# Row statistics by way of DRAM in place of TensorE transposes, with nine row sums on ScalarE and idle transposes

**Profile.** How to read it: one execution, slowest core, us unless ns; L and a number is a source line. 1 busy time by engine, 2 the same in 40 slices (tenths; PEclk the granted TensorE clock), 3 DMA queues, 4 the chain that set the end, 5 groups by cost and what they waited for, 6 DMA issues and landing times.

```text
span 423.6 us, 6111 instructions
## 1 busy us (share of the span) xinstructions
PE 413.8 (98%) x1857; PEld 336.3 (79%) x1857; DVE 379.4 (90%) x580; ACT 239.9 (57%) x427; POOL 74.3 (18%) x73
## 2 busy tenths in 40 slices
...
GB/s 288 424 416 161 63 356 264 296 221 290 220 279 198 275 333 366 335 310 295 351 219 224 200 131 268 226 304 351 334 295 360 342 132 140 173 205 129 240 227 195
DMA packets 45280, 110.51 MB, mean 261 GB/s; under 512 B 4928, under 2 KB 6208, under 8 KB 44480
## 3 DMA queue, kind: packets, MB, share of 16 engines
...
## 4 chain that ended last, share of the span: by engine, by line
PE 92%; DVE 3%; DMA 1%; issue 1%; ACT 0%; DVEq 0%
PE psA L1015 29%; PE psA L1017 28%; PE psA L1016 28%; PE psA L1114 4%; DMA a_raw<-in_up_dram 1%; PE psM L1052 1%; PE psM L1061 1%; PE psM L1068 0%; DVE cst L1519 0%; DVE cst L1513 0%; DVE temp L1418 0%; DVE cnt L1344 0%; PE psA L1052 0%; DVE cst L1499 0%; ACT a_raw L1246 0%
## 5 line engine op out<-in xcount | busy, mean ns | idle before, releaser
L1015 PE MATMUL psA<-b_hi,a_hi 128*128 128x512 f32 (+1 forms) x444 | 173.1, 390 | 0.1
L1017 PE MATMUL psA<-b_hi,a_lo 128*128 128x512 f32 (+1 forms) x444 | 172.1, 388 | 0.0
L1016 PE MATMUL psA<-b_lo,a_hi 128*128 128x512 f32 (+1 forms) x444 | 172.0, 387 | 0.0
L1015 PEld LDWEIGHTS psA<-b_hi,a_hi 128*128 128x128 f32 x444 | 83.4, 188 | 17.6 <-issue 0.8
L1017 PEld LDWEIGHTS psA<-b_hi,a_lo 128*128 128x128 f32 x444 | 83.4, 188 | 17.3
L1016 PEld LDWEIGHTS psA<-b_lo,a_hi 128*128 128x128 f32 x444 | 83.4, 188 | 16.5
L1398 DVE TENSOR_TENSOR b_lo<-b_raw,b_hi 128x512 fp32r<-128x512 f32 (+2 forms) x78 | 58.7, 783 | 1.3 <-ACT b_hi L1239 1.1
L1239 ACT ACTIVATE b_hi<-b_raw 128x512 fp32r<-128x512 f32 (+2 forms) x66 | 44.8, 716 | 22.8 <-DVE b_raw L1408 6.7
L1283 ACT ACTIVATE snaps<-psA 128x512 f32<-128x512 f32 x39 | 22.9, 591 | 43.8 <-PE psA L1017 43.8
L1225 ACT ACTIVATE a_hi<-s_raw 128x512 fp32r<-128x512 f32 x52 | 31.1, 623 | 21.2 <-DVE s_raw L1389 21.1
L1398 DVE TENSOR_TENSOR a_lo<-s_raw,a_hi 128x512 fp32r<-128x512 f32 x52 | 36.9, 722 | 0.6 <-ACT a_hi L1225 0.4
...
## 6 DMA issues: line engine op xcount, KB each, us to landing
...
```

The lines of the kernel that those rows point to most:

```text
L1015: nc.tensor.matmul(ps, l_hi, r_hi, start=first, stop=False, skip_group_check=True)
L1016: nc.tensor.matmul(ps, l_hi, r_lo, start=False, stop=False, skip_group_check=True)
L1017: return nc.tensor.matmul(ps, l_lo, r_hi, start=False, stop=over, skip_group_check=True)
```

**Old kernel.**

| what | value |
|---|---|
| time, 3 runs | 426.97 us median (424.79 to 427.93) |
| profiled execution | 425.27 us, span 423.6 us |
| TensorE busy | 413.8 us (98%) |
| VectorE busy | 379.4 us (90%) |
| ScalarE busy | 239.9 us (57%) |
| GpSimd busy | 74.3 us (18%) |
| chain that ended last | TensorE 92%, VectorE 3%, DMA 1% |
| TensorE's waits that the waits view names | 5.4 us in all, the longest 1.6 us |
| mean DMA rate | 261 GB/s |

**Computes.**

```python
xn = layernorm(x)                                  # x: (2, 1024, 1024), over the last axis
# attention part: weight masked in 32x32 blocks
s = einsum('bsk,nk->bsn', xn, w_masked) + bias
# ffn part: base plus eight LoRA experts, mixed by a softmax over the mean row
q = einsum('bi,ki->bk', xn.mean(axis=1), Wq)
coeffs = softmax(q @ lora_keys.T / sqrt(128))
base = einsum('bsi,oi->bso', xn, W_org)
h = einsum('bsi,eir->bser', xn, lora_down)
delta = einsum('be,bser,ero->bso', coeffs, h, lora_up)
out = x + s * silu(base + delta)
```

**Change tried.**

- BA becomes a DMA that stores the statistics of tile t (128 rows of two values) to `stat_dram`; BC becomes a DMA that loads them back, broadcast to all partitions. Both are on SP's queue. The BP transposes, their PSUM banks and ScalarE's two copies per tile go.
- Tiles 2, 3, 5, 7, 8, 9, 10, 11 and 12 have their row sum (R) on ScalarE, in eight activations of 128 columns with an accumulator; the other seven stay on VectorE.
- Z steps, of four idle transposes each, stand between the first steps of TensorE (Z0 to Z6).
- The order of the steps is new on every engine, the work in each being the same.

```diff
+IDLE = 4
 ORDER:
   SP
-    LX2 LX0 LM0 LW0.0 LX1 LW0.1 LM1 LX3 LW1.0 LW1.1 LM2 LW2.0 LI LX4 LM3 LK LW3.0 LX5 LY RS1 RS0 LX6 LX8 RS2 ST2
...
+    LX1 LX0 LM0 LW0.0 LX2 LW0.1 LM1 LX3 LW1.0 LW1.1 LM3 LM2 LK LW2.0 LY LX4 LI LX5 RS2 LW3.0 ST3 RS1 LX6 RS3 LT6
+    RS0 BA6 LX8 BC6 LX10 BA8 LT7 ST7 LX7 BC8 ST6 RS4 ST2 LX9 BA7 LX12 BA10 BC7 ST14 LT8 ST13 LX11 RS5 BA9 ST12
...
   TensorE
-    TX0.0 CP0 TX0.1 P0 TX1.0 TX1.1 TX2.0 CP1 P1 TX2.1 P2 P3 CP2 TX3.0 P4 TX3.1 P5 P6 K CP3 P7 TX4.0 TX4.1 P8 P9
-    P10 P11 TX5.0 TX5.1 P12 P13 P14 P15 P16 BP6 BP7 P17 P18 P19 P20 BP8 P21 P22 BP9 P23 P24 BP10 BP11 P25 P26
...
+    Z0 Z1 Z2 TX0.0 Z3 Z4 CP0 TX0.1 Z5 Z6 P0 TX1.0 TX1.1 CP1 TX2.0 TX2.1 P1 P2 TX3.0 CP3 P3 CP2 TX3.1 P4 K P5
+    TX4.0 TX4.1 P6 P7 P8 P9 P10 TX5.0 P11 TX5.1 P12 P13 P14 P15 P16 P17 P18 P19 P20 P21 P22 P23 P24 P25 P26 P27
...
   VectorE
-    SN0 SN2 CA0.1 CB0 CM0 W0.0 W0.1 W0.2 SN1 LN1.0 CB1 CM1 V0 SN3 W1.1 VB0.0.1 V2 VB0.0.3 R1 VB0.1.0 VB0.0.0 CB2
...
+    SN1 SN0 LN0.0 CA0.1 CB0 CM0 SN2 W0.2 LN1.1 W0.3 LN2.0 V4 VB0.0.0 CB1 LN2.1 CM1 SN3 V0 V2 CA3.1 VB0.1.0 LN3.0
...
   GpSimd
-    SR0 LN0.0 SR2 LN0.1 LN2.0 LN2.1 W0.3 SR1 LN1.1 W1.0 SR3 LN3.1 LN3.0 W2.0 SR4 LN4.0 LN4.1 SR5 XR6 LN5.1
...
+    SR1 LN1.0 SR0 LN0.1 W0.0 W0.1 SR2 W1.0 W1.1 SR3 W2.0 SR4 LN4.1 XR6 SR5 LN5.1 LN5.0 XR8 XR7 XR10 XR9 S3.1
...
+    stat_dram = nc.dram_tensor("stat_dram", [NT, P, 2], F32, kind="Internal").ap()
-        bcst, _ = at("bcst", [P, 2, 2, P], F32, r2_at)
-        bc, _ = at("bc", [P, 2, 2, P], F32, r2_at + H * 4)
+        bc, _ = at("bc", [P, 2, P, 2], F32, r2_at + H * 4)
+        unused, _ = at("unused", [P, 4, P], F32, r2_at)
...
+                elif kind == "BA":          # SP
+                    t = st[1]
+                    sp.wait_ge(pool_rstd, rstd_num[(t,)] + 1)
+                    sp.dma_start(stat_dram[t], stat[:, t % 2, :]).then_inc(stat_stored[t % 2], 16)
+                elif kind == "BC":          # SP
+                    t = st[1]
+                    sp.wait_ge(stat_stored[t % 2], 16 * nth_x(t))
+                    if t - 2 >= 2 * WFIRST:
+                        wait_rows(sp, t - 2)
+                    sp.dma_start(bc[:, t % 2, :, :].rearrange("p r s -> p (r s)"),
+                                 stat_dram[t].rearrange("(o r) s -> o (r s)", o=1).to_broadcast([P, 2 * P]))\
+                      .then_inc(bc_loaded[t % 2], 16)
...
-                elif kind == "BP":
-                    t = st[1]
-                    bank = take_misc(st)
-                    pe.wait_ge(act_bcst, ba_num[(t,)] + 1)
-                    for k in range(2):
-                        ins = nc.tensor.matmul(bank[:, k * P:(k + 1) * P], bcst[:, t % 2, k, :], ident[:, :],
-                                               start=True, stop=True, is_transpose=True)
-                    ins.then_inc(pe_B, 1)
+                elif kind == "Z":
+                    for _ in range(IDLE):
+                        nc.tensor.matmul(psA[:, ACC - 1, 0:P], ident[:, :], ident[:, :], start=True, stop=True,
+                                         is_transpose=True)
...
-                elif kind == "BA":          # ScalarE
...
-                    nc.scalar.activation(bcst[:, half, :, :],
-                                         stat[:, half, :].rearrange("p (s o) -> p s o", o=1).to_broadcast([P, 2, P]),
-                                         ACT.Copy).then_inc(act_bcst, 1)
-                elif kind == "BC":          # ScalarE
...
-                    act.wait_ge(pe_B, bp_num[(t,)] + 1)
-                    nc.scalar.activation(bc[:, half, :, :].rearrange("p s r -> p (s r)"),
-                                         misc_bank(("BP", t))[:, 0:2 * P], ACT.Copy).then_inc(act_bc, 1)
+                elif kind == "R":           # ScalarE
+                    t = st[1]
+                    wait_rows(act, t)
+                    for k in range(KC):
+                        before = KC * ract_num[(t,)] + k
+                        if before >= 4:
+                            act.wait_ge(act_R, before - 3)
+                        nc.scalar.activation(unused[:, k % 4, :], x_tile(t // 2, t % 2)[:, k * P:(k + 1) * P], ACT.Copy,
+                                             accum_out=xpart[:, t, k:k + 1]).then_inc(act_R, 1)
...
                 elif kind == "N":           # VectorE
...
-                    minus_mean, rstd = [bc[:, half, k, :].rearrange("p (o r) -> p o r", o=1).to_broadcast([P, KC, P])
+                    minus_mean, rstd = [bc[:, half, :, k].rearrange("p (o r) -> p o r", o=1).to_broadcast([P, KC, P])
                                         for k in range(2)]
                     dve.wait_ge(xq_loaded[u % 2][half], 16 * xq_count(u))
-                    dve.wait_ge(act_bc, bc_num[(t,)] + 1)
+                    dve.wait_ge(bc_loaded[half], 16 * nth_x(t))
```

More of the change, by code:

```diff
@@ L132 @@
[L132 to L136, removed]
@@ L137 @@
-    P105 P106 P107 P108 P109 P110 P111 P112 P113 P114
-    """,
-    """
[L140 to L158, removed]
@@ L159 @@
-    QS99 H93 H97 QF98 H95 H98 QO100 QS103 H96 QF102 QF101 QS105 H99 H100 QO107 QS106 QF105 QS109 QF108 H101 H102
-    QS111 QF111 QF112 QO113 TF0 TF1
-    """,
-    """
-    SN0 SN2 CA0.1 CB0 CM0 W0.0 W0.1 W0.2 SN1 LN1.0 CB1 CM1 V0 SN3 W1.1 VB0.0.1 V2 VB0.0.3 R1 VB0.1.0 VB0.0.0 CB2
-    VB0.0.2 VB0.1.1 QC2 CM2 V1 CA3.1 SN4 CB3 V3 V6 R0 V4 VB0.7.0 V5 KD CM3 W3.0 SN5 VB0.2.0 V8 T0.0.3 QC3 QC7
-    LN5.0 V10 R4 V7 R3 R2 QC6 V11 T0.0.4 QC12 QC13 V9 VB0.6.0 VB0.4.0 N7 N6 QC15 QC18 R6 S3.2 QC14 R5 N8 QC19
@@ L166 @@
[L166 to L179, removed]
-    QR72 V69 V73 QR70 V70 V74 QM74 QR74 QM73 QR73 QC77 S12.1 QM77 QR77 S12.2 QM79 S12.4 QC80 V72 QM80 QR79 V71
@@ L181 @@
-    S12.3 V76 QR80 UT1.1.1 V75 VU1.1.1 UT1.1.0 VU1.1.0 QC83 UT1.3.0 UT1.3.1 QM83 QC84 UT1.2.0 UT1.2.1 QM84 QR83
-    QR84 QM85 VU1.5.1 UT1.4.0 UT1.4.1 VU1.2.0 QR85 VU1.2.1 VU1.6.0 VU1.6.1 QC86 EG1.0.0 VU1.4.1 EA1.0.0 QM86
-    VU1.5.0 QR86 EG1.0.1 VU1.7.0 EG1.1.0 VU1.7.1 VU1.3.0 VU1.4.0 VU1.3.1 EA1.1.0 EG1.0.3 EG1.1.1 EA1.0.3 EA1.0.2
-    VB2.0.0 EA1.1.3 VB2.2.0 VB2.1.0 EA1.0.1 VB2.0.1 EA1.1.2 EA1.1.1 T2.0.3 T2.1.1 T2.0.2 VB2.2.1 T2.0.4 EG1.3.0
-    VB2.1.1 T2.1.3 EG1.2.0 EA1.3.0 EA1.2.0 VB2.3.0 VB2.3.1 T2.1.4 EG1.2.1 VB2.0.2 VB2.0.3 VB2.4.1 VB2.4.0
@@ L186 @@
-    EG1.2.3 EG1.3.1 EG1.3.3 EA1.2.3 EA1.3.3 V78 EA1.2.2 VB2.2.2 EA1.2.1 VB2.1.2 EA1.3.1 EA1.3.2 T2.2.1 T2.3.1
-    V77 VB2.2.3 VB2.1.3 T2.2.2 VB2.3.2 T2.3.3 VB2.3.3 T2.3.2 T2.2.4 T2.3.4 VB2.4.2 VB2.4.3 V79 VB2.5.2 V80
-    VB2.6.3 VB2.5.0 VB2.5.1 VB2.6.2 VB2.5.3 V81 VB2.6.0 V82 S13.1 S13.2 V87 VB2.6.1 S13.3 V83 QC92 QC88 QC93 V86
-    V84 V85 V88 QM92 S14.2 QM93 QM88 QR88 QR92 QM94 V89 V92 QR94 QC98 QR93 S14.3 QC95 S15.1 V90 V91 QM95 S15.2
-    V93 V95 V94 QR95 QM98 QC101 QM100 QR98 V97 QC102 QR100 QM101 QR101 QM102 V99 QC105 V96 V100 V98 QM107 QC108
@@ L191 @@
-    QM105 S15.4 QR105 QM108 QR107 QR108 QC111 V101 QM111 QC112 V102 QR111 QM112 QR112 QM113 TQ0 QR113 TM0 TQ1
+    LX1 LX0 LM0 LW0.0 LX2 LW0.1 LM1 LX3 LW1.0 LW1.1 LM3 LM2 LK LW2.0 LY LX4 LI LX5 RS2 LW3.0 ST3 RS1 LX6 RS3 LT6
+    RS0 BA6 LX8 BC6 LX10 BA8 LT7 ST7 LX7 BC8 ST6 RS4 ST2 LX9 BA7 LX12 BA10 BC7 ST14 LT8 ST13 LX11 RS5 BA9 ST12
+    BC9 RS6 LX14 LT9 ST18 LT10 ST15 LX13 BA12 BA11 ST22 BC10 DL0 ST19 RS9 LX15 RS7 BA13 ST25 LT11 BC11 RS8 ST28
+    DS0.0 BA15 ST23 DS0.1 ST31 RS11 DL1 LT12 LT13 BA14 RS10 BC12 BC13 ST30 DS1.0 DS1.1 ST38 ST32 DL2 BC14 ST35
@@ new lines @@
+    LT15 BC15 RS13 ST37 RS12 LT14 ST39 ST42 LG8.0 DS2.0 DS2.1 DL3 RS14 ST44 ST46 ST45 LG8.1 LU0.1.0 LU0.1.1
+    DS3.0 LU0.7.0 DS3.1 LU0.7.1 LU0.3.0 ST52 ST51 LE0.0.0 LU0.3.1 LU0.2.0 LD0.1.1 LD0.0.0 LU0.2.1 LD0.1.0
+    LD0.0.1 ST49 LD0.0.2 LE0.0.1 LE0.1.0 LD0.1.2 LE0.1.1 LE0.0.3 LD0.0.3 LE0.1.3 LE0.0.2 LD0.2.0 LE0.1.2 LD0.1.3
+    LD0.3.0 LD0.2.1 LE0.3.0 LE0.2.1 LD0.3.1 LD0.2.2 LE0.2.0 LG9.0 LE0.3.1 ST56 LD0.3.2 ST58 LE0.2.3 LD0.3.3
+    LE0.3.3 LE0.2.2 LD0.2.3 ST57 RS15 LE0.3.2 ST55 LB1 LR0 LR2 LG9.1 LR1 LG10.0 LB2 LG10.1 LB0 LB3 LB4 LG11.0
@@ new lines @@
+    ST60 LB5 ST64 LR4 LR3 LG11.1 ST65 LR5 LB6 ST66 ST67 LB8 LR6 LG12.1 LB7 LG12.0 LR8 LR7 ST72 ST70 LB10 LR10
+    LB12 LB9 LR12 ST73 LR11 LR9 LB11 ST74 LU1.1.0 LU1.7.0 LU1.1.1 LB14 LU1.7.1 ST77 LR13 LU1.3.0 ST79 LU1.3.1
+    LB13 LD1.1.0 ST80 LU1.2.0 LR15 LD1.0.0 LU1.2.1 LR14 LB15 LD1.0.1 LE1.0.0 LD1.1.1 LD1.0.3 LE1.1.0 LE1.0.1
+    LD1.0.2 LD1.1.2 LD1.1.3 LE1.1.1 LE1.0.3 LE1.1.3 LE1.0.2 LD1.2.1 LD1.3.0 LD1.2.0 LE1.1.2 LD1.3.2 LE1.3.0
+    LE1.2.0 LD1.3.1 ST84 LE1.2.1 LG13.0 LE1.3.1 LD1.2.2 LB16 LE1.2.3 ST83 LE1.3.3 LD1.2.3 LE1.3.2 LE1.2.2
@@ new lines @@
+    LD1.3.3 LB19 LB18 LR17 LG13.1 ST85 ST86 LB17 LR18 LR16 LG14.0 LG14.1 LB20 LB23 LR19 LG15.1 LG15.0 ST92 LR20
+    LB21 ST88 ST93 LR23 ST94 LB25 LR21 LB24 ST98 LR25 LR22 ST95 LB22 LB27 LR24 LR27 ST102 ST101 LR26 LB29 ST100
+    LB26 LB28 LR31 LR28 ST105 LR30 ST107 LB30 LB31 LR29 ST108 ST111 ST112 ST113 TS0 TS1
+    """,
+    """
+    Z0 Z1 Z2 TX0.0 Z3 Z4 CP0 TX0.1 Z5 Z6 P0 TX1.0 TX1.1 CP1 TX2.0 TX2.1 P1 P2 TX3.0 CP3 P3 CP2 TX3.1 P4 K P5
```

(24 more changed lines are left out.)

85 lines of the change are left out of this document (59 added, 26 removed).

**Estimate beforehand.** The prediction took TensorE to bound the kernel, busy for 413.8 of 423.6 us. From 427.0 us it took 2.5 us for the start and 2.5 us for the BP steps, giving 422.0 us, range 416.5 to 428.0.

**After the run.** New time over old: 1.039, so slower.

| | before | after |
|---|---|---|
| time | 425.95 us (4 runs, 424.79 to 427.93) | 442.33 us (4 runs, 440.60 to 445.59) |
| ratio, 95% interval | | 1.039 (1.035 to 1.044) |
| span of the profiled execution | 423.6 us | 440.9 us |
| TensorE busy | 413.8 us (98%) | 417.8 us (95%) |
| VectorE / ScalarE busy | 379.4 / 239.9 us | 374.8 / 255.4 us |

The change makes the kernel slower by 3.9%, 16.4 us. From the page after: the slices of TensorE and of its granted clock, 11 us each, and the chain that ended last.

A forecast was written before the change was run, and what follows sets the result against it.

The forecast's parts named there:

- The start: First 30 us on TensorE: idle transposes hold the clock up and CP1 moves ahead; 2.5 us gained.
- saturated loads: First stage: DMA engines are saturated, so later loads may not come sooner, taking back part of the early gain.
- Ten BP steps less: Steady part: 20 pipelined transposes leave TensorE, 0.11 to 0.15 us each, 2 to 3 us gained in all.
- Neither engine sets TensorE's pace there: Steady part: row sums move from VectorE to ScalarE, which loses two copies per tile; counted as nothing for TensorE.
- Late statistics: Steady part: dependent DMA trips and busier ScalarE bring third-pair tiles late, TensorE waits; about 432 us, chance 0.16 slower by over 1%.
- ScalarE's 72 more operations: Steady part: small row sums added to ScalarE, shown busy for 19.0 of 20 us from 80 us on.
- The other orders: Rest of the step orders, shuffled with the same operations: counted zero, uncertain by 2 us either way.

**Why the prediction was wrong.**

The forecast was 422.0 us, 5 us faster, and the kernel became 16.4 us slower. The main cause is the way of the statistics through DRAM. A tile's statistics now take two dependent DMA trips in place of a TensorE transpose. For tile 7 that was 11.6 us from the start of the store to the normalisation, in place of 2.4 us from the start of the first copy. With the statistics sent by TensorE again under the new orders the kernel took 435.6 us against 445.5 us with DRAM (both with all row sums on VectorE), so the route costs 9.9 us there. Put alone into the kernel before, it made it 454.5 us, 28 us slower.

The cost has two parts that no run separates. One is the trips themselves. The other is that the other transfers on the queue land later: the loads of natural tiles issued from 45 to 160 us took 7.2 us in the median with the route and 4.1 us without it, under the same orders. For tile 7 the normalisation came 14.5 us later than before the change. Of that, 5.8 us lie between GpSimd's last operation on its statistics and the normalisation, and 8.7 us ahead of it, where its load was issued 4.9 us later and took 8.9 us, not 4.0. Below, products are those of TensorE's order, counted from 0.

- **The start was to give 2.5 us.** The mechanism was right: the idle transposes held the granted clock at 1.00 between 10 and 20 us, where it had been 0.50 and 0.82, and the first eight matmuls took 3.94 us, not 6.04. The term was too large. The first product started 0.3 us later, as its masked weight now came from GpSimd, and TensorE waited 0.9 us for the counts of the next mask, which came at 17.73 us in both kernels. At product 10, 50 us into the kernel, 0.7 us of the gain were left. The prediction named saturated loads as a part that is taken back, and allowed about 0.3 us for it.
- **Ten BP steps less were to give 2 to 3 us.** (A BP step is two transposes of a tile's statistics.) With the route alone TensorE was 0.4 us ahead at product 22, after the first three BP steps, and 0.1 us ahead before them. That is 0.1 to 0.15 us a step and 1 to 1.5 us for ten, worked out. The size was too large, and the sign was right until the first normalisation came late.
- **"Neither engine sets TensorE's pace there", so nothing was counted.** This is the step that failed most: the sum has no term for what the new route makes VectorE and ScalarE wait. The two are in-order queues that hold the work which frees TensorE's banks and makes its operands. VectorE waited 5.9 us for the broadcast load ahead of a normalisation; the evacuation behind it came at 88.4 us, and TensorE had stood 4.4 us for that bank. Their busy share says nothing on this: VectorE's fell from 90% to 85% while it became the thing waited for.
- **Late statistics, with 432 us, were given as the other side, with a chance of 0.16 for slower by over 1%.** This was the right mechanism, with the wrong weight and size. The landing times in the table of DMA issues of the kernel before, 3.6 to 5.9 us in the median for its bulk transfers, were enough to price it. Two in a row are 7 to 12 us per tile, worked out, against two ScalarE copies of about 0.4 us and 0.6 us for the transposes of two tiles. 11.6 us was measured. The Trainium skill, page "DMA: Bandwidth & Descriptors", section "Two DMAs through the same engine are not ordered", says that the issuing engine has to wait on the first DMA's semaphore before it issues the dependent one. The kernel does so, and the trace shows the price: the load back was issued at 79.37 us, 5.0 us after its store, when that had landed. The prediction also said of this side that TensorE's clock falls again when it waits, and it did: the granted clock was 0.50 from 60.8 to 64.0 us and from 88.2 to 94.8 us, where it had been 1.00 before the change. The second stretch held 13 matmuls that started 0.43 us apart in place of 0.23, which is 2.6 us, worked out.
- **ScalarE's 72 more operations were a part of that side.** They are not the cost. They run 0.29 us each, and with the nine sums back on VectorE the kernel took 445.5 us, not less.
- **The other orders counted zero, 2 us either way.** This is not settled. The new orders, without the route and with the sums on VectorE, left 9.5 us (435.6 against 426.1 us). About 3 us of it are those sums, which stood in VectorE's way before product 7. Another 4.2 us come between products 16 and 18, where TensorE waited 2.5 us for ScalarE at a BP step that was put in again, and its clock fell to 0.50; this belongs to that run and not to the changed kernel. The remaining 2 us or so were not taken apart, and 16.4 us less 9.9 leave 6.5 us of the changed kernel without a cause that a run shows. Nor did each engine keep the same operations: five steps went from VectorE to GpSimd (W0.0, W0.1, W1.1, LN1.0, LN5.0) and eleven from GpSimd to VectorE (among them seven halves of the normalisation of tiles 0 to 4), which no run here took back.

The visible stalls are not additive. The first, which made TensorE 6 us late, stood where ScalarE had the statistics of tile 8 ahead of work that TensorE needed. Moving these statistics back removed it and left 443.3 us. A slot for each tile's statistics took 14.2 us of ScalarE's waits away and left 441.5 us. With the small stores issued by GpSimd as well, the tile load left SP 2.7 us earlier and the kernel took 440.3 us. In the first case TensorE stood 13.2 us for the bank behind the next late normalisation. In the last, what it had gained was lost again later, behind waits of VectorE of 2.8 us for a broadcast load and 5.1 us for a bulk store to land. That fits a pace set by how long transfers take to land, and not by who waits for them; it was not shown by taking that time away.
